# A second layer's value projection of the past tile, moved from the heads' loop into the linear attention, with its weights loaded twice

## The chip, the cores and the metric

One Trainium2 chip, all 8 cores, no exchange between them. The metric is the device time of one execution, in microseconds, of the slowest core.

## What is computed

A block with x of shape (4, 256, 256), float32: `x = x + 0.5 ffn(layernorm(x))`, then `x = x + gla(layernorm(x))`, then `x = x + 0.5 ffn(layernorm(x))` with the same ffn weights. Cut to what matters:

```python
def ffn(x):                                   # S = 256 tokens, D = 256, H = 16 heads of 128
    h = rmsnorm(x, ln1_w)
    q, k, v = h @ wq, h @ wk, h @ wv          # each (S, 16 * 128)
    a = softmax(causal(q k^T / sqrt(128)))    # per head
    x = x + (a v) @ wo
    t = rmsnorm(x, ln2_w)
    return x + routed experts (top 6 of 16, 176 wide) + shared expert (352 wide)

def gla(x):                                   # linear attention, elementwise on 256 channels
    q, k, v = split(x @ W_qkv.T);  q, k = elu(q) + 1, elu(k) + 1
    return (q * cumsum(k * v) / (q * cumsum(k) + eps)) @ W_out.T * 0.25
```

Core 2b + half works on sequence b: it holds tile 0 (the first 128 tokens, the past tile) and its own tile. The first ffn and the linear attention are done for both tiles. The second ffn has queries for the own tile only, but its attention needs keys and values of both.

## The kernel before

**Numbers in halves.** Products are made from float32 values split in a high and a low half of type fp32r: a product of two split operands is three passes (high by low, high by high, low by high). So each matmul result that is used again is evacuated twice: ACT copies the high half (`v_high`, `qk_high`), DVE subtracts it from PSUM for the low half (`v_low`, `qk_low`). Weights are split the same way: SP loads a piece to `raw`, ACT (or POOL, for pieces in `POOL_ROUNDS`, L441) makes the high half, and POOL alone the low half (L446), strictly in the order `ORDER`. `weight_ready` counts the low halves.

**Pieces and the ring.** The attention's weights are 32 pieces of 128x512: `qk` of a head (16), `wv` and `wo` of a pair of heads (8 each), in a ring of 8 places. SP may run ahead by some nine pieces (STAGING). `SCHEDULE` says at which step ACT rounds a piece; that of qk(j+1) is two steps ahead of its use. Of the second layer, the first 8 pieces are rounded while the first ffn's experts end (parts ("moe", 0, 14 to 17)), and POOL makes their low halves there too, ahead of `past_norm` (the layer norm of tile 0, on POOL).

**The second attention.** `attention(1)` starts with project_qk(0), project_qk(1), scores(0), project_v of the own tile, scores(1), project_qk(2), transpose_probs(0), context(0). Then for j = 2 to 15 PE issues transpose_probs(j-1), scores(j), project_qk(j+1), context(j-1), project_v, project_out(j-2). DVE issues masked_scores(j) (L758), probsT_low(j-1) (L783), normalise(j) (L770, L775), qk_low(j+1) (L740, L748), context_low(j-1) (L790, L793), v_low (L729); ACT issues probsT_high (L539), exponentials (L530), qk_high (L521), context_high (L545), a rounding (L500), v_high (L513). A step's project_v makes pair (j+1)//2, tile (j+1)%2: tile 0 in odd steps, the own tile in even ones. All projections of v use one bank, `v_bank`.

**The gap ahead of it.** After the experts come the own tile's share of the linear attention, then the layer norm of both tiles and their transposes (`transpose_z(3, 0)` and `(3, 1)`, `hT_high(3, t)`). PE has waits there and fills them with `keep_warm(n)`: n matmuls of zeros (L1118). Two past projections are made there already, (pair 0, tile 0) and (pair 1, tile 0); step j = 1 has none (`EARLY_V`).

```python
                    gla_turn(1)
                    keep_warm(2, bank[4])
                    gla_output(1)
                    project_v(1, 0, 0, wait_hT_high(3, 0))
                    keep_warm(12, bank[1])
                    transpose_z(3, 1)
                    project_v(1, 1, 0)
                    keep_warm(1, bank[1])
```

`project_v` is a `product` of 6 matmuls of 256 columns (L1078).

Of the kernel before, what the change touches and what calls it, by code (L numbers as in the profile page):

```python
# [27 lines left out]
P = 128  # L28
# [64 lines left out]
EARLY_V = 1, 1  # L93
# [21 lines left out]
START, POOL_START = 4, 2  # L115

# [29 lines left out]
PARTS = ("start", 0), ("att", 0), ("moe", 0), ("att", 1), ("moe", 1)  # L146
# [31 lines left out]
def program(nc, x_in, att_in, gu_in, dn_in, ln_in, ident_in, mask_in, sums_in, out):  # L178
    ctx = ExitStack()
    with ctx:  # L180
# [22 lines left out]
        work = sb("work", 3584)  # L203
        probs = [work[:, 768 + 384 * s:768 + 384 * s + 384] for s in range(2)]
        tanh_t = [work[:, 1536 + WIDEST * s:1536 + WIDEST * s + WIDEST] for s in range(2)]
        hid_t = [work[:, 2304 + WIDEST * s:2304 + WIDEST * s + WIDEST] for s in range(2)]

        g_kq, g_r = [work[:, 512 * t:512 * t + 512] for t in range(TILES)], work[:, 1024:1536]
        g_kv, g_den = work[:, 3072:3328], work[:, 3328:3584]
# [6 lines left out]
        ident, mask = sb("ident", P), sb("mask", 384)  # L216

        sums_raw, sums = work[:, 3072:3072 + 2 * P], sb("sums", 2 * P, F32R)
        lnw = sb("lnw", 2 * DC)
        stats, mv = sb("stats", TILES * 6), sb("mv", TILES * 2)  # L220
# [27 lines left out]
        v_bank = bank[5][:, 0:256]  # L248
        ctx_bank = bank[6][:, 0:S]
# [17 lines left out]
        def att_place(L, kind, n):  # L267
            return ring_place(ATT_PIECES * L + ATT_ORDER.index((kind, n)))
# [15 lines left out]
        def place(piece):  # L284
            return {"att": att_place, "moe": moe_place, "gla": gla_place}[piece[0]](*piece[1:])
# [17 lines left out]
        centre_ready = sem("centre_ready")  # L303
        past_stats, pool_step, z_past_ready = sem("past_stats"), sem("pool_step"), sem("z_past_ready")
# [39 lines left out]
        def v_made(L, p, t):  # L344

            early = {(0, 0): 0, (1, 0): 1, (0, 1): 2}
            return H * L + (early.get((p, t), 2 * p + t) if L else 2 * p + t)

        def v_made_both(L, p):
            return max(v_made(L, p, t) for t in range(TILES)) + 1  # L350
# [5 lines left out]
        def wait_for_place(eng, piece):  # L356

            if piece[0] == "gla":
                eng.wait_ge(wo_done, H)
            elif piece[0] == "att":  # L360
                r = ATT_PIECES * piece[1] + ATT_ORDER.index(piece[2:])
                if r < RING:
                    return
                if r < ATT_PIECES + RING and piece[1]:
                    eng.wait_ge(down_done, piece_units(0, ROLLED[-1]) + 1)
                    return
                L, old = divmod(r - RING, ATT_PIECES)
                kind, n = ATT_ORDER[old]
                if kind == "qk":
                    eng.wait_ge(qk_done, H * L + n + 1)  # L370
                elif kind == "wv":
                    eng.wait_ge(v_done, v_made_both(L, n))
                else:
                    eng.wait_ge(wo_done, H * L + 2 * n + 2)
            elif piece[2] in ROLLED:
                n = ROLL_ORDER.index(piece[2:])
                if n < ROLL:
                    eng.wait_ge(wo_done, H * piece[1] + H)
                else:
                    g, part = ROLL_ORDER[n - ROLL]  # L380
                    eng.wait_ge((gate_done, up_done, down_done)[part], piece_units(piece[1], g) + 1)
# [52 lines left out]
        def _(pool):  # L434
# [38 lines left out]
            next_at = POSITION[SCHEDULE[min(w for w in SCHEDULE if w[:2] == ("att", 1))][0]]  # L473
# [8 lines left out]
        def _(act):  # L482
# [25 lines left out]
            nc.scalar.activation(ss[:, 0:1], lnw[:, 0:1], ACT.Exp)  # L508

            def v_high(L, p, t):  # L510
                act.wait_ge(v_done, v_made(L, p, t) + 1)
                a = 512 * (p % 2) + 256 * t
                nc.scalar.activation(Vh[:, a:a + 256], v_bank, ACT.Copy).then_inc(v_hi, 1)  # L513

            def attention(L):
# [33 lines left out]
                if L == 0:  # L549
                    v_high(L, 0, 0)  # L550
                qk_high(1)
                round_weights("att", L, -1)
                exponentials(0)
                v_high(L, 0, 1)
                exponentials(1)
                round_weights("att", L, 0)
                for j in range(1, H + 1):
# [8 lines left out]
                    if j + 1 < H and (L, j) != EARLY_V:  # L566
# [57 lines left out]
            for L in range(2):  # L624
# [31 lines left out]
                if L == 0:  # L656
# [5 lines left out]
                    v_high(1, 0, 0)  # L662
                    hT_high(3, 1)
                    v_high(1, 1, 0)
# [3 lines left out]
        def _(dve):  # L668
# [63 lines left out]
            def attention(L):  # L732
# [71 lines left out]
                for j in range(1, H + 1):  # L804
# [9 lines left out]
                    if j + 1 < H and (L, j) != EARLY_V:  # L814
# [185 lines left out]
            for L in range(2):  # L1000
# [39 lines left out]
                if L == 0:  # L1040
# [19 lines left out]
                    v_low(1, 0, 0)  # L1060
                    hT_low(3, 1)
                    v_low(1, 1, 0)
# [5 lines left out]
        def _(pe):  # L1068
# [78 lines left out]

            def attention(L):
# [45 lines left out]
                def context(j):  # L1194
# [5 lines left out]
                    pe.wait_ge(v_ready, v_made_both(L, p))  # L1200
                    after(pe, ctx_ready, g)
                    def values(t): return part((Vh, Vl), 512 * (p % 2) + 256 * t + HD * (j % 2), HD)
# [27 lines left out]
                if L == 0:  # L1230
                    project_v(L, 0, 0)
                project_qk(1)
                scores(0)
                project_v(L, 0, 1)
                scores(1)
# [5 lines left out]
                for j in range(2, H):  # L1241
# [6 lines left out]
                    context(j - 1)  # L1248
                    if j + 1 < H:
                        project_v(L, (j + 1) // 2, (j + 1) % 2)  # L1250
# [116 lines left out]
            for L in range(2):  # L1367
# [32 lines left out]
                if L == 0:  # L1400
# [8 lines left out]
                    keep_warm(8, bank[4])  # L1409
                    gla_turn(1)  # L1410
# [76 lines left out]
```

## Time and profile before

| | us |
|---|---|
| median of 3 runs | 268.43 |
| lowest and highest | 268.22, 271.48 |
| the profiled execution | 267.91 |
| its span on the slowest core (core 6) | 266.1 |
| spans of the 8 cores | 263.2 to 266.1 |
| PE, DVE, ACT, POOL busy | 253.3, 197.8, 157.9, 171.1 |

Core 6's profile is the one read here. The profiled execution's own time is 1.8 us more than its span. Busy PE includes the zeros of `keep_warm`, and the ends of matmuls are modelled, so a full PE is not proof that it sets the pace. The granted TensorE clock is at 2.4 GHz (1.00) from 20 us on.

### The profile page before, as it was taken

To read this page: it belongs to the slowest core of one execution; us is meant where nothing else is said; L and a number is where in the kernel's file an instruction comes from. 1 tells how busy PE (TensorE), PEld (TensorE's weight loads), DVE (VectorE), ACT (ScalarE), POOL (GpSimd) and SP (SyncE) were. 2 spreads that over 40 slices of the span, in tenths; PEclk is the share of its full clock that TensorE was granted. 3 is DMA by queue.
4 is the path that set the end of the run, shared out by engine and by line. 5 is a ranking of instruction groups with operands and counts; after the bars stand their busy time and mean duration, and the time that the engine had idled before them with its cause. 6 is when DMAs were issued, how large, how long until landed. Compare 5 with 4: busy or idle time off the path is not lost.

```text
span 266.1 us, 5565 instructions; the slowest of 8 cores (263.2 to 266.1 us)
## 1 busy us (share of the span) xinstructions
PE 253.3 (95%) x1843; PEld 231.6 (87%) x1847; DVE 197.8 (74%) x704; ACT 157.9 (59%) x405; POOL 171.1 (64%) x142
## 2 busy tenths in 40 slices
PE   8699999999998989999999998989999999999995
PEld 2397999999997679999999984588999999599995
DVE  4558888787877599555488988668888888578553
ACT  1549868787855467665547724136677776265551
POOL 1637899999965079999415825021999996067550
PEclk9799999999999999999999999999999999999999
DMA  5954558676454136686522330000455435223000
GB/s 129 299 160 134 151 150 227 174 190 175 117 159 127 67 118 154 184 226 171 177 81 80 120 121 0 2 11 28 120 159 160 118 121 154 87 60 118 2 0 20
DMA packets 16011, 32.29 MB, mean 121 GB/s; under 512 B 1904, under 2 KB 2672, under 8 KB 15984
## 3 DMA queue, kind: packets, MB, share of 16 engines
q1 hardware_dynamic: 15264, 31.41, 41.0%
q10 hardware_dynamic: 720, 0.53, 0.7%
q8 instruction: 15, 0.25, 0.4%
q14 instruction: 12, 0.10, 0.1%
HBM read 31.80 MB, written 0.13 MB: 120 GB/s over the span
## 4 chain that ended last, share of the span: by engine, by line
PE 60%; DVE 24%; ACT 7%; DMA 3%; issue 2%; POOL 2%; ACTq 0%; DVEq 0%
PE bank L1078 40%; PE bank L1223 5%; ACT bank L530 4%; PE bank L1179 4%; DVE QK L740 3%; PE bank L1286 3%; DVE work L775 3%; DMA lnw<-ln_dram 3%; PE bank L1118 2%; PE bank L1190 2%; DVE bank L758 2%; DVE Vl L729 2%; DVE Cl L793 2%; PE bank L1095 2%; DVE work L856 2%
## 5 line engine op out<-in xcount | busy, mean ns | idle before, releaser
L446 POOL TENSOR_TENSOR ring_l<-raw,ring_h 128x512 fp32r<-128x512 f32 (+1 forms) x82 | 115.3, 1421 | 56.3 <-ACT ring_h L500 54.8
L500 ACT ACTIVATE ring_h<-raw 128x512 fp32r<-128x512 f32 (+1 forms) x67 | 45.2, 693 | 0.0
L1078 PE MATMUL bank<-ring_h,hT 128*128 128x256 f32 (+1 forms) x200 | 35.9, 301 | 0.0
L530 ACT ACTIVATE bank<-bank,nmax 128x256 f32<-128x256 f32 (+1 forms) x48 | 19.7, 410 | 25.7 <-DVE nmax L758 25.7
L849 DVE SCALAR_TENSOR_TENSOR work<-work,bank 128x192 f32<-128x192 f32 (+2 forms) x54 | 15.7, 332 | 20.3 <-ACT work L585 20.2
L446 POOL TENSOR_TENSOR kept_l<-raw,kept_h 128x768 fp32r<-128x768 f32 (+3 forms) x18 | 29.8, 1663 | 0.7
L1078 PEld LDWEIGHTS bank<-ring_h,hT 128*128 128x128 f32 x200 | 30.2, 189 | 0.0
L1078 PE MATMUL bank<-hT,ring_h 128*128 128x256 f32 x192 | 28.7, 286 | 0.0
L1078 PE MATMUL bank<-kept_h,hT 128*128 128x384 f32 (+3 forms) x144 | 28.2, 317 | 0.0
L1118 PE MATMUL bank<-zeros 128*128 128x512 bf16 x81 | 24.8, 436 | 1.4 <-DVE zeros L982 1.2
L1078 PEld LDWEIGHTS bank<-hT,ring_h 128*128 128x128 f32 x192 | 25.8, 195 | 0.0
L1179 PE MATMUL bank<-QK 128*128 128x128 f32 (+1 forms) x144 | 24.9, 298 | 0.2 <-DVE QK L748 0.2
L1078 PEld LDWEIGHTS bank<-kept_h,hT 128*128 128x128 f32 x144 | 23.5, 188 | 0.0
L740 DVE TENSOR_TENSOR QK<-bank,QK 128x512 fp32r<-128x512 f32 (+2 forms) x48 | 20.7, 460 | 3.3 <-ACT QK L521 3.3
L1078 PE MATMUL bank<-ring_l,hT 128*128 128x256 f32 (+1 forms) x100 | 22.3, 304 | 0.9 <-DVE Vl L729 0.9
L592 ACT ACTIVATE PT<-bank 128x384 fp32r<-128x384 f32 (+1 forms) x27 | 12.6, 466 | 16.9 <-PE bank L1286 16.8
L585 ACT ACTIVATE work<-bank,half_rstd 128x384 f32<-128x384 f32 (+2 forms) x27 | 14.8, 553 | 12.5 <-PE bank L1078 11.4
L441 POOL TENSOR_SCALAR ring_h<-raw 128x512 fp32r<-128x512 f32 x15 | 9.4, 626 | 17.4 <-PE bank L1078 11.2
L775 DVE TENSOR_SCALAR work<-bank,rinv 128x256 f32<-128x256 f32 (+1 forms) x48 | 19.6, 436 | 1.1
L521 ACT ACTIVATE QK<-bank 128x512 fp32r<-128x512 f32 (+1 forms) x32 | 17.4, 544 | 5.1 <-PE bank L1078 5.0
L1078 PE MATMUL bank<-hT,ring_l 128*128 128x256 f32 x96 | 19.9, 288 | 0.0
L758 DVE CUSTOM_DVE_ANT_0 bank<-bank,mask 128x256 f32<-128x256 f32 (+1 forms) x48 | 17.7, 396 | 2.7 <-PE bank L1179 2.6
(161 smaller groups left out, 614.6 us busy)
## 6 DMA issues: line engine op xcount, KB each, us to landing
raw<-att_dram SPq DMA_DIRECT2D x68, 256.0 KB, 3.1
raw<-gu_dram SPq DMA_DIRECT2D x18, 384.0 KB, 3.4
raw<-dn_dram SPq DMA_DIRECT2D x10, 384.0 KB, 3.3
raw<-gu_dram SPq DMA_DIRECT2D x4, 256.0 KB, 3.0
raw<-dn_dram SPq DMA_DIRECT2D x2, 256.0 KB, 3.5
raw<-gu_dram SPq DMA_DIRECT2D x1, 368.0 KB, 3.8
raw<-gu_dram SPq DMA_DIRECT2D x1, 352.0 KB, 6.0
mask<-mask_dram ACTq DMA_DIRECT2D x1, 192.0 KB, 7.7
```

The source lines that it names most:

```text
L446: nc.gpsimd.tensor_tensor(lo, raw_place(n), hi.bitcast(F32), ALU.subtract)\
L500: nc.scalar.activation(place(piece)[0], raw_place(n), ACT.Copy).then_inc(act_rounded, 1)
L521: nc.scalar.activation(QKh[:, 512 * (g % 2):512 * (g % 2) + qkn], qk_bank(g)[:, 0:qkn], ACT.Copy).then_inc(qk_hi, 1)
L530: last = nc.scalar.activation(score_bank(g)[:, a:b], score_bank(g)[:, a:b], ACT.Exp, bias=nmax[:, q:q + 1], scale=-1.0, accum_out=rsum[:, ...
L585: nc.scalar.activation(tanh_t[u % 2][:, 0:width(u)], gate_bank(u), ACT.Tanh, scale=half_rstd[:, t:t + 1])\
L740: return v.tensor_tensor(QKl[:, a + o:a + o + n], qk_bank(g)[:, o:o + n], QKh[:, a + o:a + o + n].bitcast(F32), ALU.subtract)
L758: return v.tensor_tensor_reduce(out=score_bank(g)[:, a:b], in0=score_bank(g)[:, a:b], in1=added[:, a:b], scale=-SCALE, scalar=3.0e38, op0= ...
L775: last = v.tensor_scalar(probs[g % 2][:, a:b], score_bank(g)[:, a:b], rinv[:, q:q + 1], None, ALU.mult)
L849: made = [wrote(v.scalar_tensor_tensor(tanh_t[u % 2][:, o], tanh_t[u % 2][:, o], 1.0, gate_bank(u)[:, o], ALU.add, ALU.mult)) for o in halves]
L1078: last = nc.tensor.matmul(o, a, b, start=start and n == 0, stop=stop and n == len(hi + lo) - 1, skip_group_check=not (start and stop))
L1118: nc.tensor.matmul(idle[:, :], zeros[:, 0:P], zeros[:, :], start=True, stop=True)
L1179: last = nc.tensor.matmul(score_bank(g)[:, a:a + keys], part(qk, P * m, P)[q], part(qk, qn, keys)[k], start=n == 0, stop=q == 1, skip_grou ...
```

## The change

Seven of the eight past projections of the second layer are made in the gap, the eighth in the head of `attention(1)`; in the loop only the own tile's stay. Their weights, the eight `wv` pieces, are rounded into the ring as pieces `("past", p)` where the first 8 pieces of the layer were, and loaded a second time for the own tile. The layer's first three pieces (qk0, wv0, qk1) are rounded wholly by POOL, in the new part ("gap", 1); the next ones, qk2 and wv1, by ACT inside `attention(1)`, and wv pieces of the loop move from POOL to ACT. The low half of a past v isn't made by DVE: PE adds the product of minus identity and the high half to the bank, and ACT copies what is left. Four banks are used in turn. The values stay in places of their own.

```diff
+GAP_PIECES = 3
+PAST_V_BEFORE = 5
+PAST_V_AFTER = [0, 0, 0, 0, 1, 2, 5, 6]
@@ weight_schedule
-                where = ("moe", 0, 14 + n // 2) if n < RING else at[piece]
+                where = ("gap", 1, 0) if n < GAP_PIECES else at[piece]
+    for p in range(PAIRS):
+        plan.setdefault(("moe", 0, 14 + p // 2), []).append(("past", p))
@@ POOL_ROUNDS
-               | {p for w in SCHEDULE if w[:2] == ("att", 1) for p in SCHEDULE[w] if p[2] in ("wv", "wo")})
+               | set(SCHEDULE["gap", 1, 0])
+               | {p for w in SCHEDULE if w[:2] == ("att", 1) for p in SCHEDULE[w] if p[2] == "wo"})
@@ the place of a second-layer piece in the ring
+                if r < RING:
+                    after(eng, past_v_done, L * (r + 1))
                     return
@@ banks
+        def past_v_bank(p): return bank[(5, 6, 0, 1, 5, 6, 5, 6)[p]][:, 0:256]
@@ ACT, ahead of everything
             nc.scalar.activation(ss[:, 0:1], lnw[:, 0:1], ACT.Exp)
+            nc.scalar.activation(minus[:, :], ident[:, :], ACT.Copy, scale=-1.0).then_inc(minus_ready, 1)
+            def past_v_high(p):
+                act.wait_ge(past_v_done, p + 1)
+                nc.scalar.activation(past_v[p][0], past_v_bank(p), ACT.Copy).then_inc(past_v_hi, 1)
+            def past_v_low(p):
+                act.wait_ge(past_v_rest, p + 1)
+                nc.scalar.activation(past_v[p][1], past_v_bank(p), ACT.Copy).then_inc(past_v_ready, 1)
@@ ACT, attention(1)
                 qk_high(0)
+                    past_v_low(PAIRS - 2)
                 qk_high(1)
+                    past_v_high(PAIRS - 1)
                 round_weights("att", L, -1)
                 exponentials(0)
                 v_high(L, 0, 1)
+                    past_v_low(PAIRS - 1)
                 exponentials(1)
@@ ACT, gap
                     gla_output_high(1)
-                    v_high(1, 0, 0)
+                    past_v_high(0)
+                    for p in range(1, PAST_V_BEFORE):
+                        past_v_high(p)
+                        past_v_low(p - 1)
                     hT_high(3, 1)
-                    v_high(1, 1, 0)
+                    for p in range(PAST_V_BEFORE, PAIRS - 1):
+                        past_v_high(p)
+                        past_v_low(p - 1)
@@ DVE, gap
-                    v_low(1, 0, 0)
                     hT_low(3, 1)
-                    v_low(1, 1, 0)
@@ PE
+            def project_past_v(p, rest=None):
+                w = weights("past", p)
+                product(past_v_bank(p), [(hT(c, 0, P), part(w, 256 * c, 256)) for c in range(DC)], stop=False,
+                        rest=rest).then_inc(past_v_done, 1)
+            def past_v_less_high(p):
+                pe.wait_ge(past_v_hi, p + 1)
+                nc.tensor.matmul(past_v_bank(p), minus[:, :], past_v[p][0], start=False, stop=True,
+                                 skip_group_check=True).then_inc(past_v_rest, 1)
@@ PE, attention(1)
                 project_qk(0)
+                    past_v_less_high(PAIRS - 2)
                 project_qk(1)
+                    pe.wait_ge(past_v_ready, PAIRS - 2)
+                    project_past_v(PAIRS - 1)
                 scores(0)
+                after(pe, past_v_ready, L * (PAIRS - 1))
                 project_v(L, 0, 1)
+                    past_v_less_high(PAIRS - 1)
                 scores(1)
@@ the loop, on PE, ACT and DVE: project_v, v_high and v_low of the second layer only for the own tile
+                    if j + 1 < H and (L == 0 or (j + 1) % 2 == OWN):
@@ PE, gap
                     gla_turn(1)
-                    keep_warm(2, bank[4])
+                    project_past_v(0, wait_hT_high(3, 0))
                     gla_output(1)
-                    project_v(1, 0, 0, wait_hT_high(3, 0))
-                    keep_warm(12, bank[1])
+                    for p in range(1, PAST_V_BEFORE):
+                        after(pe, past_v_ready, PAST_V_AFTER[p])
+                        project_past_v(p)
+                        past_v_less_high(p - 1)
+                    keep_warm(1, bank[2])
                     transpose_z(3, 1)
-                    project_v(1, 1, 0)
-                    keep_warm(1, bank[1])
+                    for p in range(PAST_V_BEFORE, PAIRS - 1):
+                        after(pe, past_v_ready, PAST_V_AFTER[p])
+                        project_past_v(p)
+                        past_v_less_high(p - 1)
```

The rest of the diff moves scratch tiles (`work` is split, `moe_work` takes a part) so that the past values find room.

## Rows read from the trace of the kernel before

**Rows 1.** Busy time by stretch; (x) is the count of instructions.
```profile
core 6: us, PE busy (x) PEld busy (x) DVE busy (x) ACT busy (x) POOL busy (x), PEclk, DMA share, GB/s
163.00:174.40 11.40, 9.48 (x52) 5.34 (x53) 8.58 (x28) 2.08 (x7) 1.73 (x3) 1.00 0.01 1
...
190.20:226.50 36.30, 36.10 (x305) 35.87 (x304) 31.61 (x122) 25.84 (x75) 32.24 (x31) 1.00 0.51 148
```

**Rows 2.** Timeline of DVE, one step: start, us, engine, line, operation.
```profile
196.82 0.42 DVE L758 CUSTOM_DVE_ANT_0 bank<-bank,mask 128x256 f32<-128x256 f32 x1
...
197.94 0.16 DVE L770 RECIPROCAL rinv<-rsum 128x1 f32<-128x1 f32 x1 [0.35 <-ACT bank L530]
...
199.07 0.28 DVE L748 TENSOR_TENSOR QK<-bank,QK 128x128 fp32r<-128x128 f32 x1
...
199.78 0.41 DVE L729 TENSOR_TENSOR Vl<-bank,Vh 128x256 fp32r<-128x256 f32 x1
200.11 0.42 DVE L758 CUSTOM_DVE_ANT_0 bank<-bank,mask 128x256 f32<-128x256 f32 x1
```

**Rows 3.** Timeline of PE, the same step.
```profile
198.81 0.28 PE L1223 MATMUL bank<-ring_l,Ch 128*128 128x256 f32 x1
198.93 0.28 PE L1223 MATMUL bank<-ring_h,Ch 128*128 128x256 f32 x1
...
199.30 0.60 PE L1179 MATMUL bank<-QK 128*128 128x256 f32 x3
```

**Rows 4.** Timeline of all engines, the third head's scores (j = 2).
```profile
182.11 0.80 PE L1179 MATMUL bank<-QK 128*128 128x256 f32 x3
...
183.02 0.42 DVE L758 CUSTOM_DVE_ANT_0 bank<-bank,mask 128x256 f32<-128x256 f32 x1
```

**Rows 5.** Timeline of PE, gap and head of the second attention.
```profile
167.89 0.48 PE L1078 MATMUL bank<-Vl,Ch 128*128 128x256 f32 x2
...
169.40 2.76 PE L1118 MATMUL bank<-zeros 128*128 128x512 bf16 x12
172.23 0.44 PE L1132 MATMUL bank<-ident,Z 128*128 128x128 f32 x2
173.59 0.47 PE L1078 MATMUL bank<-ring_l,hT 128*128 128x256 f32 x2 [0.92 <-DVE Vl L729]
...
175.76 0.34 PE L1089 MATMUL bank<-hT,ring_l 128*128 128x128 f32 x2
...
178.88 0.34 PE L1089 MATMUL bank<-hT,ring_l 128*128 128x128 f32 x2
...
180.26 0.44 PE L1190 MATMUL bank<-ident,work 128*128 128x128 f32 x2
```

**Rows 6.** Timeline of ACT, gap and first steps.
```profile
172.70 0.63 ACT L489 ACTIVATE hT<-bank,lnw 128x128 fp32r<-128x128 f32 x2 [2.73 <-PE bank L1132]
...
184.76 0.62 ACT L500 ACTIVATE ring_h<-raw 128x512 fp32r<-128x512 f32 x1
185.31 0.39 ACT L513 ACTIVATE Vh<-bank 128x256 fp32r<-128x256 f32 x1
```

**Rows 7.** Timeline of POOL, around the start of the loop.
```profile
176.10 0.62 POOL L441 TENSOR_SCALAR ring_h<-raw 128x512 fp32r<-128x512 f32 x1 [11.16 <-PE bank L1078]
176.80 1.28 POOL L446 TENSOR_TENSOR ring_l<-raw,ring_h 128x512 fp32r<-128x512 f32 x1
185.47 1.29 POOL L446 TENSOR_TENSOR ring_l<-raw,ring_h 128x512 fp32r<-128x512 f32 x1 [7.38 <-ACT ring_h L500]
```

**Rows 8.** Timeline of ACT, start of the kernel.
```profile
8.86 1.08 ACT L619 ACTIVATE Z<-X,shift,scales 128x256 f32<-128x256 f32 x2
```

**Rows 9.** Timelines of the gap and of step j = 3, DVE and POOL.
```profile
171.76 0.41 DVE L707 TENSOR_SCALAR Z<-X,mv,scales 128x256 f32<-128x256 f32 x1
...
188.76 1.29 POOL L446 TENSOR_TENSOR ring_l<-raw,ring_h 128x512 fp32r<-128x512 f32 x1
...
189.60 0.59 DVE L707 TENSOR_SCALAR Y<-X,mv,scales 128x256 f32<-128x256 f32 x1
```

More of the change, by code:

```diff
@@ L143, in weight_schedule @@
     return plan
-PARTS = ("start", 0), ("att", 0), ("moe", 0), ("att", 1), ("moe", 1)
+PARTS = ("start", 0), ("att", 0), ("moe", 0), ("gap", 1), ("att", 1), ("moe", 1)
 SCHEDULE = weight_schedule()
@@ L202, in program @@
         Ch, Cl = sb("Ch", 2 * S, F32R), sb("Cl", 2 * S, F32R)
[L203 to L209, printed above, removed]
+        with nc.sbuf_tensor("past_pairs", [P, 2048], F32R) as past_pairs:
+            pass
+        moe_work = sb("moe_work", 2048)
+        work = sb("work", 1536)
+        probs = [work[:, 256 + 384 * s:256 + 384 * s + 384] for s in range(2)]
+        tanh_t = [moe_work[:, 512 + WIDEST * s:512 + WIDEST * s + WIDEST] for s in range(2)]
+        hid_t = [moe_work[:, 1280 + WIDEST * s:1280 + WIDEST * s + WIDEST] for s in range(2)]
+        g_kq, g_r = [moe_work[:, 0:512], work[:, 0:512]], work[:, 512:1024]
+        g_kv, g_den = work[:, 1024:1280], work[:, 1280:1536]
         g_num = g_kv
@@ L216, in program @@
         ident, mask = sb("ident", P), sb("mask", 384)
-        sums_raw, sums = work[:, 3072:3072 + 2 * P], sb("sums", 2 * P, F32R)
+        minus = sb("minus", P, F32R)
+        sums_raw, sums = work[:, 1024:1024 + 2 * P], sb("sums", 2 * P, F32R)
         lnw = sb("lnw", 2 * DC)
+        past_v = [[past_pairs[:, 512 * n + 256 * k:512 * n + 256 * k + 256] for k in range(2)] for n in range(4)]
+        past_v += [[a[:, 256 * n:256 * n + 256] for a in (GKh, GKl)] for n in range(2)]
+        past_v += [[a[:, 512 * n:512 * n + 256] for a in (Vh, Vl)] for n in range(2)]
         stats, mv = sb("stats", TILES * 6), sb("mv", TILES * 2)
@@ L284, in place @@
         def place(piece):
-            return {"att": att_place, "moe": moe_place, "gla": gla_place}[piece[0]](*piece[1:])
+            return {"att": att_place, "moe": moe_place, "gla": gla_place, "past": ring_place}[piece[0]](*piece[1:])
         def raw_place(n):
@@ L344, in v_made @@
         def v_made(L, p, t):
-            early = {(0, 0): 0, (1, 0): 1, (0, 1): 2}
-            return H * L + (early.get((p, t), 2 * p + t) if L else 2 * p + t)
+            return H + p if L else 2 * p + t
         def v_made_both(L, p):
-            return max(v_made(L, p, t) for t in range(TILES)) + 1
+            return v_made(L, p, OWN) + 1
         def rounded_before(n, by_pool):
@@ L359, in wait_for_place @@
                 eng.wait_ge(wo_done, H)
+            elif piece[0] == "past":
+                eng.wait_ge(down_done, piece_units(0, ROLLED[-1]) + 1)
             elif piece[0] == "att":
[L361 removed]
+                L, r = piece[1], ATT_ORDER.index(piece[2:])
                 if r < RING:
+                    after(eng, past_v_done, L * (r + 1))
                     return
[L364 to L368, printed above, removed]
+                kind, n = ATT_ORDER[r - RING]
                 if kind == "qk":
@@ L420, in _ @@
                     source = att_in[ATT_ORDER.index(piece[2:])]
+                elif piece[0] == "past":
+                    source = att_in[ATT_ORDER.index(("wv", piece[1]))]
                 elif piece[0] == "gla":
@@ L472, in _ @@
             gla_k_low()
-            next_at = POSITION[SCHEDULE[min(w for w in SCHEDULE if w[:2] == ("att", 1))][0]]
+            next_at = POSITION[SCHEDULE["gap", 1, 0][0]]
             for n in range(past_at, next_at):
@@ L1200, in context, with values @@
                     pe.wait_ge(v_ready, v_made_both(L, p))
+                    after(pe, past_v_ready, L * PAIRS)
                     after(pe, ctx_ready, g)
-                    def values(t): return part((Vh, Vl), 512 * (p % 2) + 256 * t + HD * (j % 2), HD)
+                    def values(t):
+                        if L == 1 and t != OWN:
+                            return part(past_v[p], HD * (j % 2), HD)
+                        return part((Vh, Vl), 512 * (p % 2) + 256 * t + HD * (j % 2), HD)
                     def pt(a, n): return part((PTh, PTl), 384 * (g % 2) + a, n)
@@ L1248, in attention @@
                     context(j - 1)
+                    if j + 1 < H and (L == 0 or (j + 1) % 2 == OWN):
+                        project_v(L, (j + 1) // 2, (j + 1) % 2)
                     if j + 1 < H:
-                        project_v(L, (j + 1) // 2, (j + 1) % 2)
                         project_out(j - 2)
```

16 lines of the change are left out of this document (12 added, 4 removed).

## The prediction

> **What bounds the kernel now.** I read the busy time by stage first. The stretch that the change touches has two parts. In the linear attention and behind it (163 to 174.4 us) no engine is full, and PE spends half its matmuls on zeros; there a chain of short DVE, ACT and PE steps sets the pace. In the second attention's loop (190.2 to 226.5) PE is busy 36.1 of 36.3 us, POOL 32.2 and DVE 31.6 [rows 1]. So PE looks like the bound of the loop. The DVE's own list corrects that [rows 2]: from L758 of one head (196.82) to L758 of the next (200.11) it has a single gap, 0.35 us, and that one is ACT's exponential, which itself waits for L758. The loop is closed without PE: 3.29 us. PE's step is as full: a 128x256 matmul starts every 0.12 us [rows 3], and its 305 matmuls in 36.3 us, 28 a step, leave no gap [rows 1]. Two chains of equal length run side by side. Shortening one alone gives little; what the change gives must be read from where both get shorter.
>
> A number used often below: the third score matmul starts at about 199.54 and is over at 199.30 + 0.60 = 199.90 [rows 3], and DVE begins on the scores at 200.11, because it is still at L729, begun at 199.78 and holding the engine 0.33 us [rows 2].
>
> **The loop, part by part.** Six of the 14 full steps (odd j, 3 to 13) lose one project_v, v_high and v_low.
> PE: 6 matmuls by 0.12 = 0.71 us less in such a step, 4.3 us in all [rows 3].
> DVE: L729 costs 0.33 from start to start [rows 2]; 6 by 0.33 = 2.0 us less.
> But the two meet in scores. These wait for L748, which ends at 199.07 + 0.28 = 199.35 [rows 2], and finish 0.55 later, at 199.90. In the third head, where DVE did wait for the scores, it began 0.11 after their end: 182.11 + 0.80 = 182.91, then 183.02 [rows 4]. So without L729 the next L758 starts at about 200.0, not at 199.78: the step gains 0.11, not 0.33. Only the step j = 3, where the residual's L707 already fills DVE up to 190.2 us [rows 9], keeps its 0.33. Sum: 0.33 + 5 x 0.11 = 0.9 us gained. Bounds: 4.3 (PE alone sets the pace) and 0 (the freed slot is eaten). I take 0.9, since rows 2 and 3 show the path through the scores directly.
> ACT gets a rounding of wv instead of v_high in these steps: 0.55 from start to start in place of about 0.3 for a copy of 0.39 [rows 6]. ACT has its slack just there (it waits for L758 each step), so nothing. If that cover were gone, it would cost 0.3 a step.
> POOL now rounds a high half for wo alone: per two steps four low halves and one high half, 4 x 1.3 + 0.7 = 5.9 us instead of 6.6 [rows 7], against a loop of 6.5. It is relieved, but it has lost its head start: before, eight of the layer's pieces lay ready when the loop began, now three.
>
> **The stretch ahead of the loop.** Seven of eight past projections go here, each 6 matmuls plus one with minus identity, 0.84 us on PE, and two activations on ACT. They stand where PE multiplied zeros, so most cost nothing; the cover is the DVE chain of the norm, 168.9 to 172.2, in which before only keep_warm(12) ran.
> (a) project_past_v(0) (0.71) replaces keep_warm(2) (2 x 0.23) ahead of gla_output(1), whose first matmul stood at 167.89 [rows 5] and waited in part for ACT's halves, not for the zeros. It moves by about 0.04.
> (b) Past 1 to 4: gla_output's six matmuls behind 167.93 end near 168.7; four times 0.84 gives 172.1, one keep_warm makes 172.3; the transposes stood at 172.23 [rows 5]. Plus 0.07, which contains (a). ACT keeps up with two copies per 0.84 us.
> (c) POOL rounds qk0, wv0 and qk1 wholly, 0.7 + 1.3 = 2.0 us each [rows 7], from 168.1 on, when past 0 frees the ring. It was idle there. DVE's centring L707 in the same chain took 0.41 with POOL idle, and the same instruction 0.59 at 189.60, when POOL was in an operation that ended at 188.76 + 1.29 = 190.05 [rows 9]. I take 0.1. Bounds: 0, and one whole POOL operation, 1.3.
> (d) Behind the transposes: past 5 (0.71) and the subtraction of 4 run at once. Past 6 waits for past_v_ready 5, thus for ACT's low half of 4, which is queued behind hT_high(3,1) (172.77 + 0.63 = 173.4 [rows 6]) and the high half of 5 (0.3) and takes 0.39: 174.1 for past 6, and 0.84 later, at 174.93, project_qk(0). Before, project_qk(1) stood at 175.76 [rows 5] and the ten matmuls ahead of it need 1.2, so project_qk(0) in effect began at 174.57; the stall on v_low (0.92 [rows 5]) is gone, so the net cost is 0.36. Queued behind this wait is all of the second attention.
> (e) The head of attention: subtraction 6 (0.12), past 7 (0.71) and subtraction 7 (0.12) stand on PE ahead of scores(1): 0.95 more, of which 0.4 falls in the wait on L748 that stood ahead of scores(0). ACT gets a low half, the high half of 7, and two roundings (qk2 and wv1, 0.54 each), all ahead of exponentials(0). In order: project_qk(0) from 174.93, the subtraction, project_qk(1) from 176.2, past 7 from 177.4, its result at 178.3, ACT's copy of it, then qk2 from 178.6 to 179.2 (0.62); POOL's low half 0.1 later, 1.29 long [rows 6, 7], to 180.6. project_qk(2) started at 178.88 [rows 5] with its weights ready long before; now it starts at 180.6, and 1.2 later, at 181.8, come the transposes that stood at 180.26 [rows 5]: 1.54 late. This contains (b) and (d). Everything up to the third head shifts by it; the exponentials are late too, but less. I bound it by the PE work alone, 0.7, and by another piece of ACT and POOL in the row (0.62 + 1.29), 3.4.
> (f) The start: `minus` is one more activation, put right between the one that the load of lnw released and Z at 8.86 [rows 8]. A 128-column copy; its nearest row is Z itself, two for 1.08. I take 0.3; bounds 0 and 0.5.
> (g) SP gets 8 more loads of 256 KB. DMA is nearly idle in the gap (share 0.01) and half used in the loop [rows 1]. POOL has no piece left from 164.9 to 176.1 (11.16 idle) [rows 7], so the staging is free by then and holds the layer's first nine pieces ahead of the gap. Nothing.
>
> **The sum.** 267.91 (the profiled execution: span 266.1 and 1.8 around it) + 0.3 + 0.1 + 1.54 - 0.9 = 268.95. The median of the runs is 0.5 above the profiled time, so 269.4 is what I expect as a median. About 2% (5.4 us) is what a measurement tells from no change, so this is no change, with a lean to slower.
>
> The Trainium skill, "SBUF - State Buffer", section "Who interferes with whom", says that VectorE in a two-port mode and GpSimd exclude each other for a whole instruction, and that the one issued later stands still. Row 189.60 agrees: it ended 0.14 after POOL did. By that rule (c) hangs on the phase: POOL's low half of wv0 would run from 170.87 to 172.15 and the centring at 171.76 would wait for its end, near 0.1; were the operations half a slot later, 1.2.
>
> **Rivals.**
> R1, the loop follows PE: 4.3 us go and the head costs 2: 265.6 + 0.5 = 266.1. For it: PE without a gap in rows 1. Against: the closed DVE chain. Chance 0.06.
> R2, DVE follows freely: the scores come early enough for 0.33 each, 2.0 us, and the head's weights are hidden better (0.8): 267.1 + 0.5 = 267.5. For it: PE gets 0.7 us ahead in each odd step. Against: scores need L748. Chance 0.18.
> R3, the pieces are too late: without its head start POOL feeds each of the first steps just in time. qk4 needs POOL's fifth low half by 187.6, and I make it 186.5. If ACT reaches qk2 over 1.1 us later than I think, j = 3 to 5 wait too; POOL catches up only 0.5 us per two steps. Price 1 to 3 us more: 271.5. It is slower than 2% only if the waits go on through the loop, 14 by 0.4 = 5.6: 275. For it: three ready pieces instead of eight, and ACT's order. Against: POOL's 5.9 to 6.5. Chance 0.16, of it 0.03 beyond 2%.
> R4, the port: POOL's rounding, now beside the norm's chain, holds the centring for nearly a whole operation, 1.2 us: 270.6. Chance 0.1. The page named above is the rule for it.
> The forecast, 268.6 to 270.3, has 0.5. R1 and the tail of R3 are left out of the range: 267.0 to 271.8. Faster by over 2%: 0.01; slower by over 2%: 0.03; within: 0.96.
>
> **What the changed profile would show.** Right: L758 to L758 3.29 where v stays and about 3.18 where it went; PE with short gaps in the odd steps; the transposes of Z near 172.6 (0.3 from the start included); PE waiting ahead of project_qk(2) for POOL; the first probabilities' transposes about 1.9 later than before, the end of the loop about 1.0 later. Wrong: odd steps of 2.96 or of 2.6; PE waits on POOL within the loop; an L707 of over 1 us in the gap; project_qk(2) without a wait. The forecast is most open at (e), where it hangs on the order of eight short ACT instructions.

## The result, and the profile after

| | before | after |
|---|---|---|
| median, lowest, highest | 268.25, 268.19, 271.48 (6 runs) | 270.5, 269.24, 284.94 (6 runs) |
| ratio | | 1.0059 [1.0032, 1.0087] |
| profiled execution, its span | 267.91, 266.1 (core 6) | 269.24, 267.5 (core 2) |
| PE, DVE, ACT, POOL busy | 253.3, 197.8, 157.9, 171.1 | 252.9, 196.3, 165.6, 179.3 |
| DMA | 16011 packets, 32.29 MB | 17163 packets, 34.38 MB |

The kernel is slower by 0.6%: 1.6 us, between 0.9 and 2.3. Two of the changed kernel's six executions, the two longest, were disturbed and are left out of the ratio; the other four have a median of 269.85 us. Forecast were 269.4 us and 1.0 us more than before: no change that a measurement of 2% could tell, with a lean to slower. The time lies in the stated range, but the sum behind it was too small, by 1.0 us in the stretch that it speaks of, as the trace shows.

The stretches that answer to [rows 1], on core 2:
```profile
core 2: us, PE busy (x) PEld busy (x) DVE busy (x) ACT busy (x) POOL busy (x), PEclk, DMA share, GB/s
162.70:174.10 11.40, 10.00 (x68) 7.71 (x69) 8.61 (x29) 5.37 (x17) 7.46 (x9) 1.00 0.17 47
189.90:226.20 36.30, 34.32 (x271) 32.31 (x272) 31.01 (x116) 26.69 (x74) 31.22 (x28) 1.00 0.55 158
```
The projections have gone into the gap (68 matmuls for 52) and out of the loop (271 for 305), and POOL now works in the gap: 7.46 us for 1.73. The granted clock is 1.00 in both, as before.

Busy time doesn't say where 1.7 us went. Landmarks do. The norm chain of the gap starts when PE transposes the past tile's Z, and from there to the transposes of Y, behind the second attention, cores 0, 2 and 6 of each kernel of this study agree to 0.07 us; more than that they differ only ahead of it. All times are counted from there (t0): first core 6 of before, then core 2 of after.
```profile
164.99 0.44 PE L1132 MATMUL bank<-ident,Z 128*128 128x128 f32 x2 [0.80 <-POOL Z L462]
...
232.12 0.44 PE L1132 MATMUL bank<-ident,Y 128*128 128x128 f32 x2
```
```profile
164.71 0.44 PE L1166 MATMUL bank<-ident,Z 128*128 128x128 f32 x2 [0.71 <-POOL Z L478]
...
233.52 0.44 PE L1166 MATMUL bank<-ident,Y 128*128 128x128 f32 x2
```
The last row of each is the transposes of Y: t0 + 67.13 before, t0 + 68.81 after. The table has the medians of cores 0, 2 and 6, which are 67.08 and 68.81: +1.73 us. Lines of the experiments are core 2's unless another is named.

| from t0, us | before | after | difference | forecast |
|---|---|---|---|---|
| transposes of the own tile's Z | 7.24 | 7.44 | +0.20 | +0.17 |
| scores of head 0 read by DVE | 13.41 | 14.21 | +0.80 | |
| transposes of the first probabilities | 15.27 | 17.26 | +1.99 | +1.64 |
| scores of head 2 | 18.02 | 19.95 | +1.93 | +1.64 |
| step 2 to 3 | 3.29 | 3.29 | 0 | 0 |
| step 3 to 4 | 3.91 | 4.27 | +0.36 | -0.33 |
| step 5 to 6 | 3.29 | 3.35 | +0.06 | -0.11 |
| steps 7, 9, 11, 13, each | 3.29 | 3.12 | -0.17 | -0.11 |
| even steps from 4 on, each | 3.29 | 3.30 | +0.01 | 0 |
| transposes of Y | 67.08 | 68.81 | +1.73 | +0.76 |

A step here runs from L794 of one head to L794 of the next (L758 before). The full steps by DVE's timeline, for [rows 2]:
```profile
198.89 0.43 DVE L794 CUSTOM_DVE_ANT_0 bank<-bank,mask 128x256 f32<-128x256 f32 x1
...
201.86 0.41 DVE L765 TENSOR_TENSOR Vl<-bank,Vh 128x256 fp32r<-128x256 f32 x1
202.19 0.42 DVE L794 CUSTOM_DVE_ANT_0 bank<-bank,mask 128x256 f32<-128x256 f32 x1
...
204.44 0.28 DVE L784 TENSOR_TENSOR QK<-bank,QK 128x128 fp32r<-128x128 f32 x1
...
205.31 0.43 DVE L794 CUSTOM_DVE_ANT_0 bank<-bank,mask 128x256 f32<-128x256 f32 x1
```
and PE's, for [rows 3] and [rows 4]:
```profile
201.55 0.60 PE L1224 MATMUL bank<-QK 128*128 128x256 f32 x3
...
204.24 0.36 PE L1224 MATMUL bank<-QK 128*128 128x256 f32 x1
204.77 0.50 PE L1224 MATMUL bank<-QK 128*128 128x256 f32 x2 [0.17 <-DVE QK L784]
```
From 198.89 to 202.19 a v of the own tile is made and the step takes 3.30. From 202.19 to 205.31 there is none: PE is early and waits 0.17 for DVE's L784, the scores end at 204.77 + 0.50 = 205.27, and L794 begins 0.04 later.

PE in the gap and the head, for [rows 5]:
```profile
172.16 0.44 PE L1166 MATMUL bank<-ident,Z 128*128 128x128 f32 x2
...
174.05 0.50 PE L1112 MATMUL bank<-ring_l,hT 128*128 128x256 f32 x2 [0.63 <-ACT GK L538]
...
174.99 0.34 PE L1123 MATMUL bank<-hT,ring_l 128*128 128x128 f32 x2
...
180.69 0.44 PE L1123 MATMUL bank<-hT,ring_l 128*128 128x128 f32 x2 [0.79 <-POOL ring_l L462]
...
181.97 0.38 PE L1235 MATMUL bank<-ident,work 128*128 128x128 f32 x2
```
Two waits: 0.63 us ahead of past 6, on ACT's low half of 4, and 0.79 ahead of project_qk(2), on POOL. The chain of waits says what stood before the second:
```profile
178.38 0.02 ACT Vh L534
...
178.66 0.63 ACT ring_h L516
179.30 0.07 issue
179.37 1.28 POOL ring_l L462
180.65 0.04 issue
180.69 0.44 PE bank L1123 x2
```
ACT copies the high half of past 7 and rounds qk2, then POOL makes the low half, then PE may start. The norm in the gap, for [rows 9], POOL and DVE:
```profile
170.65 1.30 POOL L462 TENSOR_TENSOR ring_l<-raw,ring_h 128x512 fp32r<-128x512 f32 x1
```
```profile
171.48 0.62 DVE L743 TENSOR_SCALAR Z<-X,mv,scales 128x256 f32<-128x256 f32 x1
```
and the residual in step j = 3, also for [rows 9]:
```profile
189.51 3.81 POOL L462 TENSOR_TENSOR ring_l<-raw,ring_h 128x512 fp32r<-128x512 f32 x3
```
```profile
190.91 1.29 DVE L743 TENSOR_SCALAR Y<-X,mv,scales 128x256 f32<-128x256 f32 x1
192.24 0.43 DVE L794 CUSTOM_DVE_ANT_0 bank<-bank,mask 128x256 f32<-128x256 f32 x1
```
L743 takes 0.41 us with POOL idle [rows 9]. Here it takes 1.29. The second of POOL's three operations in a row ends near 189.51 + 2 x 1.27 = 192.05, and L743 ends at 192.20. In the gap POOL's operation ends at 171.95 and L743 at 172.10. Last, the start of the kernel, for [rows 8]:
```profile
8.29 0.20 ACT L524 ACTIVATE ss<-lnw 128x1 f32<-128x1 f32 x1 [3.92 <-DMA lnw<-ln_dram]
8.40 0.29 ACT L525 ACTIVATE minus<-ident 128x128 fp32r<-128x128 f32 x1
8.60 1.08 ACT L650 ACTIVATE Z<-X,shift,scales 128x256 f32<-128x256 f32 x2
```
Z starts 0.31 behind the activation that the load released. The same distance is 0.11 in a kernel without `minus` there (e8_start, below): 0.2 us, ahead of t0 and so not in the table.

### The profile page after: what moved, and what is told of

Read it like the earlier page. It is cut to its first block, busy times and chain, and to the rows that moved or that the text cites. A ratio compares the mean times of both kernels' runs of the same rounds, so it can differ in the third digit from the quotient of the medians.

```text
span 267.5 us, 5600 instructions; the slowest of 8 cores (265.2 to 267.5 us)
## 1 busy us (share of the span) xinstructions
PE 252.9 (95%) x1837; PEld 231.5 (87%) x1841; DVE 196.3 (73%) x696; ACT 165.6 (62%) x424; POOL 179.3 (67%) x148
## 2 busy tenths in 40 slices
DMA packets 17163, 34.38 MB, mean 129 GB/s; under 512 B 2032, under 2 KB 2800, under 8 KB 17136
## 4 chain that ended last, share of the span: by engine, by line
PE 63%; DVE 21%; ACT 8%; DMA 2%; issue 2%; POOL 2%; ACTq 0%; DVEq 0%
PE bank L1112 41%; PE bank L1224 5%; PE bank L1272 4%; ACT bank L555 4%; PE bank L1344 3%; DVE QK L776 3%; DVE work L811 3%; DMA lnw<-ln_dram 2%; DVE bank L794 2%; PE bank L1152 2%; PE bank L1235 2%; PE bank L1129 2%; DVE moe_work L892 1%; PE bank L1166 1%; DVE Cl L829 1%
## 5 line engine op out<-in xcount | busy, mean ns | idle before, releaser
L462 POOL TENSOR_TENSOR ring_l<-raw,ring_h 128x512 fp32r<-128x512 f32 (+1 forms) x90 | 124.9, 1406 | 57.6 <-ACT ring_h L516 56.4
L516 ACT ACTIVATE ring_h<-raw 128x512 fp32r<-128x512 f32 (+1 forms) x77 | 50.8, 684 | 0.0
L885 DVE SCALAR_TENSOR_TENSOR moe_work<-moe_work,bank 128x192 f32<-128x192 f32 (+2 forms) x54 | 15.7, 331 | 20.4 <-ACT moe_work L616 20.3
L1224 PE MATMUL bank<-QK 128*128 128x128 f32 (+1 forms) x144 | 26.2, 301 | 1.0 <-DVE QK L784 1.0
L1152 PE MATMUL bank<-zeros 128*128 128x512 bf16 x67 | 21.4, 446 | 1.4 <-DVE zeros L1018 1.2
L616 ACT ACTIVATE moe_work<-bank,half_rstd 128x384 f32<-128x384 f32 (+2 forms) x27 | 14.8, 553 | 12.5 <-PE bank L1112 11.4
L1224 PEld LDWEIGHTS bank<-QK 128*128 128x128 f32 x144 | 19.4, 190 | 2.4 <-DVE QK L784 2.2
L811 DVE TENSOR_SCALAR work<-bank,rinv 128x256 f32<-128x256 f32 (+1 forms) x48 | 19.6, 437 | 1.4 <-DVE rinv L806 0.3
L794 DVE CUSTOM_DVE_ANT_0 bank<-bank,mask 128x256 f32<-128x256 f32 (+1 forms) x48 | 17.7, 396 | 3.5 <-PE bank L1224 2.9
```

The costliest lines, as they stand in the source:

```text
L462: nc.gpsimd.tensor_tensor(lo, raw_place(n), hi.bitcast(F32), ALU.subtract)\
L516: nc.scalar.activation(place(piece)[0], raw_place(n), ACT.Copy).then_inc(act_rounded, 1)
L616: nc.scalar.activation(tanh_t[u % 2][:, 0:width(u)], gate_bank(u), ACT.Tanh, scale=half_rstd[:, t:t + 1])\
L794: return v.tensor_tensor_reduce(out=score_bank(g)[:, a:b], in0=score_bank(g)[:, a:b], in1=added[:, a:b], scale=-SCALE, scalar=3.0e38, op0= ...
L811: last = v.tensor_scalar(probs[g % 2][:, a:b], score_bank(g)[:, a:b], rinv[:, q:q + 1], None, ALU.mult)
L885: made = [wrote(v.scalar_tensor_tensor(tanh_t[u % 2][:, o], tanh_t[u % 2][:, o], 1.0, gate_bank(u)[:, o], ALU.add, ALU.mult)) for o in halves]
```

## The experiments

### The loop alone, without the gap's work: e1_drop_past

The kernel before, in which projections of the past tile are left out of the second layer's loop and made nowhere (on PE, ACT and DVE).
```diff
-                    if j + 1 < H and (L, j) != EARLY_V:
+                    if j + 1 < H and (L == 0 or (j + 1) % 2 == OWN):
                         v_high(L, (j + 1) // 2, (j + 1) % 2)
```

> The kernel before, with the past tile's value projection of pairs 2 to 7 left out of the loop (the context of those pairs uses stale values; weights are still loaded), so that only the relief of the loop is seen and none of its price. Theory (odd steps are closed over L748, scores, L758): about 0.17 us less in each of 5 odd steps, 3.12 instead of 3.29, and nothing in step 3, where the residual waits for POOL anyway: 0.9 us less than before, ratio 0.997. Rival PE (the loop follows PE): 6 x 0.71 = 4.3 us less, 0.984. Rival DVE (all of v_low's slot comes back): 6 x 0.33 = 2.0 us less, 0.993.

Measured: 267.39 us, ratio 0.9976 [0.9953, 0.9998]. The transposes of Y come 0.79 earlier than before. The steps are 3.12 and 3.30 in turn:
```profile
197.20 0.42 DVE L760 CUSTOM_DVE_ANT_0 bank<-bank,mask 128x256 f32<-128x256 f32 x1
200.31 0.43 DVE L760 CUSTOM_DVE_ANT_0 bank<-bank,mask 128x256 f32<-128x256 f32 x1
203.61 0.43 DVE L760 CUSTOM_DVE_ANT_0 bank<-bank,mask 128x256 f32<-128x256 f32 x1
```
So 0.8 us is all that the loop has to give, with nothing added elsewhere. The prediction's 0.9 came near this by luck, as two errors cancel: five steps give 0.17 each, not 0.11, and step 3 gives nothing instead of 0.33 (3.90 for 3.91). There the residual grew by as much as v_low had freed: it ended at 187.44, 0.15 us behind POOL's operation.
```profile
186.54 0.90 DVE L709 TENSOR_SCALAR Y<-X,mv,scales 128x256 f32<-128x256 f32 x1
```

### One engine at a time: e10_pe_only, e11_dve_only

Rivals R1 and R2 each held one engine for the pace. The first edit takes five of the six matmuls of each past projection from PE and leaves ACT and DVE as they are; the second takes v_low alone from DVE (and PE's waits for it).
```diff
+                if L == 1 and t == 0 and p >= 2:
+                    nc.tensor.matmul(v_bank, hT(0, 0, P)[0], w[0][:, 0:256], start=True, stop=True).then_inc(v_done, 1)
+                    return
```

> The kernel before, with 5 of the 6 matmuls of the past tile's value projection left out for pairs 2 to 7 (wrong values for them), DVE and ACT unchanged. Theory (PE and DVE are two full chains side by side, DVE's closed without PE): the steps stay at 3.29, nothing gained, Y's transposes at 67.1. Rival PE (the loop follows PE): 6 x 0.6 = 3.6 us less.

```diff
-                    if j + 1 < H and (L, j) != EARLY_V:
+                    if j + 1 < H and (L == 0 or (j + 1) % 2 == OWN):
                         v_low(L, (j + 1) // 2, (j + 1) % 2)
```

> The kernel before, with v_low on DVE left out for the past tile of pairs 2 to 7 (the low halves of these are stale), PE and ACT unchanged. Theory: PE's 28 matmuls fill 3.29 us on their own, so the steps stay within 0.03 of 3.29; only with both taken away (the run with the past projections dropped) do they fall to 3.12. Rival DVE (the loop follows DVE): 2.96 in odd steps, 2.0 us less in all.

Measured: with PE relieved all steps stay 3.29, and Y stands at 67.08 as before; PE only waits:
```profile
200.46 0.50 PE L1182 MATMUL bank<-QK 128*128 128x256 f32 x2 [0.17 <-DVE QK L748]
```
With DVE relieved one step is 3.12, the others 3.28 to 3.29, and Y comes 0.14 earlier; now DVE waits, since PE has no room:
```profile
202.14 0.29 DVE L793 TENSOR_TENSOR Cl<-bank,Cl 128x128 fp32r<-128x128 f32 x1
202.67 0.43 DVE L758 CUSTOM_DVE_ANT_0 bank<-bank,mask 128x256 f32<-128x256 f32 x1 [0.24 <-PE bank L1184]
```
Neither engine alone gives more than that one step of 0.17 (single executions: 268.01 and 268.03, beside 268.41 of before, a difference that single executions can't show). Both together give 0.17 in each of five steps (e1). R1 and R2 are refuted, and the two closed chains of equal length are shown.

### Qk2 and wv1 rounded by POOL too: e2_gap5

```diff
-GAP_PIECES = 3
+GAP_PIECES = 5
```

> The changed kernel, with five pieces instead of three rounded wholly by POOL in the gap (qk2 and wv1 too), so that ACT rounds nothing ahead of the first exponentials and PE doesn't wait for qk2. Theory (the head is late because of the weights' chain ACT, POOL, PE): project_qk(2) follows scores(1) at once, 0.9 us less than the changed kernel, 1.0 to 1.2 above the kernel before. Rival (the head is late because of the extra PE work and the low halves): no more than 0.2 less. POOL is busy 4 us longer in the gap.

Measured: 268.83 us, ratio 1.0027 [1.0007, 1.0047]. The wait ahead of project_qk(2) is gone:
```profile
180.72 0.52 PE L1224 MATMUL bank<-QK 128*128 128x256 f32 x3
181.08 0.34 PE L1123 MATMUL bank<-hT,ring_l 128*128 128x128 f32 x2
```
The first probabilities are transposed at t0 + 16.32 instead of 17.26: 0.94 us was the price of ACT's queue and POOL behind it. Y comes 1.41 earlier than in after, which is more. The rest comes from step 3, 3.69 for 4.27, and wasn't forecast: POOL's operations now fall otherwise there, and L743 takes 0.68, not 1.29. It ends 0.16 behind the second of POOL's three in a row.
```profile
191.39 0.68 DVE L743 TENSOR_SCALAR Y<-X,mv,scales 128x256 f32<-128x256 f32 x1
```

### The residual moved out of step 3: e3_residual, e4_before_residual

The residual reads what the norm has made, so it can stand behind the norm in the gap. In after (e3) and in before (e4):
```diff
-                    if j in (2, 3) and j - 2 in QUERY_TILES[L]:
+                    if L == 0 and j in (2, 3):
                         residual(j - 2)
@@
                     rsqrt(layer_norm(1), steps=range(4, 7))
+                    residual(OWN)
```

> The changed kernel, with the residual Y (L743, 1.29 us in step 3 beside POOL's operations) computed ahead of the second attention, where DVE and POOL are both idle. Theory (DVE and POOL exclude each other on it and the whole 1.3 is on the path): step 3 to 4 falls from 4.28 to about 3.2, 1.1 us less than the changed kernel; the moved instruction takes 0.41. Rival (its wait is hidden by the scores): under 0.3 less.

> The kernel before with the same move of the residual, as the control: step 3 to 4 falls from 3.92 to 3.29, 0.6 us less than before, ratio 0.998; by the rival nothing. The difference to the gain of the other kernel (about 0.5) is what POOL's busier schedule adds to this one instruction.

Measured: e3 268.74 us, 1.0017 [0.9994, 1.004], Y 1.37 earlier than in after; e4 268.04 us, 0.9984 [0.9955, 1.0012], Y 0.37 earlier than in before. In e3 the instruction finds POOL idle, and step 3 takes 3.12:
```profile
174.09 0.41 DVE L743 TENSOR_SCALAR Y<-X,mv,scales 128x256 f32<-128x256 f32 x1
...
187.38 0.42 DVE L794 CUSTOM_DVE_ANT_0 bank<-bank,mask 128x256 f32<-128x256 f32 x1
...
190.50 0.43 DVE L794 CUSTOM_DVE_ANT_0 bank<-bank,mask 128x256 f32<-128x256 f32 x1
```
In e4 it does not: 0.74, beside a rounding of POOL that lasts from 175.99 to 176.61, and qk_low(0) queues behind it.
```profile
176.02 0.74 DVE L707 TENSOR_SCALAR Y<-X,mv,scales 128x256 f32<-128x256 f32 x1
```
So of the 0.61 saved in step 3 (3.91 to 3.30) 0.24 is lost in the head. The residual in step 3 is worth 4.27 - 3.12 = 1.15 us in after and 0.61 in before: the same instruction costs the changed kernel 0.5 us more.

### The wait on past_v_ready in the gap: e5_banks

Two more banks for the past values, so that past 6 waits for no low half.
```diff
-PAST_V_AFTER = [0, 0, 0, 0, 1, 2, 5, 6]
+PAST_V_AFTER = [0, 0, 0, 0, 1, 0, 0, 6]
-        def past_v_bank(p): return bank[(5, 6, 0, 1, 5, 6, 5, 6)[p]][:, 0:256]
+        def past_v_bank(p): return bank[(5, 6, 0, 1, 5, 2, 3, 6)[p]][:, 0:256]
```

> The changed kernel, with past projections 5 and 6 in two banks of their own (2 and 3), so that past 6 doesn't wait for ACT's low half of 4, which stands behind hT_high(3,1). Theory (that wait delays everything behind it): project_qk(0) starts 0.85 us earlier, and so does all of the attention: 0.85 less than the changed kernel, 0.7 above the kernel before. Rival (another wait stands right behind it: POOL's third piece of the gap, or the chain of qk2's weights): under 0.3 less.

Measured: the trace follows, and the times can't tell. PE goes on without a wait, and the scores of head 0 stand at t0 + 13.33 instead of 14.21; Y comes 0.85 earlier.
```profile
171.41 0.28 PE L1190 MATMUL bank<-GK,minus 128*128 128x256 f32 x1
171.53 0.40 PE L1112 MATMUL bank<-ring_l,hT 128*128 128x256 f32 x2
```
The four runs have a median of 269.32, ratio 1.0055 [1.0036, 1.0074], about as much above before as the changed kernel itself (1.0059). But the time of the slowest core also holds the stretch ahead of t0, in which the cores differ by up to 2.9 us (t0 from 162.02 to 164.90 here). By the trace e5 should be 0.88 + 0.2 of the start = 1.1 us above before, a ratio of 1.004, and that lies within its interval. So the gain of 0.85 us is shown by the trace alone; the times neither confirm nor refute it.

### Is it the port, and which form of the instruction takes it: e7_odd, e9_psum

In after, the residual of the second layer in two instructions of 255 columns and 1; and, on e3, an unused instruction of the same kind in step 3 that writes to PSUM.
```diff
+                            for a, b in ((D * t, D * t + D - 1), (D * t + D - 1, D * t + D)):
+                                last = v.tensor_scalar(Y[:, a:b], X[:, a:b], mv3[:, t, 0:1], ...
```

```diff
+                link(v.tensor_scalar(bank[3][:, 0:D], cols(X, t), mv3[:, t, 0:1], ...
```

> The changed kernel with the residual made ahead of the attention, and in its old place in step 3 the same instruction once more, its result written to PSUM and not used. Theory (DVE and POOL exclude each other only when both of DVE's ports to SBUF are in use, which needs source and result in SBUF): beside POOL's back-to-back low halves it takes about 0.45 us, and step 3 to 4, 3.12 without it and 4.27 with the SBUF form, is 3.3 to 3.5. Rival (any read of SBUF by DVE waits for POOL): 4.0 to 4.3.

Measured, DVE of e7:
```profile
188.51 1.47 DVE L860 TENSOR_SCALAR Y<-X,mv,scales 128x255 f32<-128x255 f32 x2
```
and of e9, beside POOL's three in a row that began at 188.99:
```profile
190.40 0.54 DVE L755 TENSOR_SCALAR bank<-X,mv,scales 128x256 f32<-128x256 f32 x1
```
The odd width doesn't help, against what was expected: both together still take 1.47 us, the 255 columns alone 1.28, and step 3 grows from 4.27 to 4.46. That Y stays at 68.81 is another effect: a stall in step 5 to 6, told of below, is gone in this kernel. The output in PSUM does help: 0.54 instead of 1.29, with step 3 at 3.53 for 4.27. So it is not the read of SBUF by itself that holds DVE back. Nor is it the write: L811 in after, a `tensor_scalar` of the same size from PSUM to SBUF, takes 0.48 in every step from 2 on, POOL busy or not. What is held is the form with both ends in SBUF. The Trainium skill, "VectorE: DVE Perf Modes", section "What auto-detection actually checks", has the two-port mode where source and destination are in SBUF and their outermost dimensions are both even or equal. 255 by 255 is equal, which agrees with e7, and a PSUM operand rules the mode out, which agrees with e9 and with L811. These are single executions (269.43 and 268.72 us), read by their rows.

### `minus` behind Z: e8_start

```diff
-            nc.scalar.activation(minus[:, :], ident[:, :], ACT.Copy, scale=-1.0).then_inc(minus_ready, 1)
@@
             round_weights("start", 0, 1)
+            nc.scalar.activation(minus[:, :], ident[:, :], ACT.Copy, scale=-1.0).then_inc(minus_ready, 1)
```

> The changed kernel, with minus made after the first weights are rounded, no longer ahead of the first Z. Theory: from the activation that lnw releases to Z 0.11 us as before instead of 0.31, 0.2 us on the path, too little for the times. Rival: Z waits for something else and keeps its place.

Measured by rows: Z 0.11 behind the released activation, for 0.31.
```profile
8.49 0.20 ACT L524 ACTIVATE ss<-lnw 128x1 f32<-128x1 f32 x1 [4.12 <-DMA lnw<-ln_dram]
8.60 1.08 ACT L649 ACTIVATE Z<-X,shift,scales 128x256 f32<-128x256 f32 x2
```
Its one time, 271.83 us, is a single execution's and says nothing about 0.2 us.

### All four remedies: e6_all

The edits of e2, e3, e5 and e8 in one kernel.

> The changed kernel with all mends together: five pieces by POOL in the gap, the residual ahead of the attention, the two banks, and minus made after the first weights are rounded. Theory (the waits add up, as they stand one behind the other): 0.94 + 1.15 + 0.24 + 0.85 + 0.2 = 3.4 less than the changed kernel, from the transposes of the past tile to those of Y 65.6 us instead of 67.1 before; ratio to before 0.994 to 0.996. Rival (they overlap, the PE work in the head sets the pace): at least 1 us of it is missing and the kernel is level with the one before.

Measured: 266.55 us, ratio 0.9956 [0.9935, 0.9976]. From head 1 on the steps are 3.85, 3.29, 3.12, 3.30, 3.12, and so on without an exception, and Y stands at t0 + 65.69: 3.12 earlier than in after and 1.39 earlier than in before.
```profile
190.06 0.42 DVE L794 CUSTOM_DVE_ANT_0 bank<-bank,mask 128x256 f32<-128x256 f32 x1
193.18 0.43 DVE L794 CUSTOM_DVE_ANT_0 bank<-bank,mask 128x256 f32<-128x256 f32 x1
196.48 0.42 DVE L794 CUSTOM_DVE_ANT_0 bank<-bank,mask 128x256 f32<-128x256 f32 x1
```
The residual, now ahead of the attention, finds POOL at work on its five pieces there and takes even longer than in step 3 of after (core 0, beside an operation of POOL from 172.62 to 173.92):
```profile
172.67 1.40 DVE L743 TENSOR_SCALAR Y<-X,mv,scales 128x256 f32<-128x256 f32 x1
```
It costs nothing: DVE has spare time there, and the scores of head 0 stand at t0 + 13.33, as in e5. This is the fastest kernel of the study, 0.4% ahead of before. Against e4, which has the residual moved as well but not the change (Y at t0 + 66.71), the change in this form is worth 1.0 us by the trace.

## Why the prediction was right, and where it was not

The range and the verdict of no change held, since the forecast saw that the loop gives little and that the head costs more. The range of 267.0 to 271.8 was also wide enough to cover a sum that missed 1.0 us between t0 and Y. By its steps, from the table:

**The bound of the loop** (two chains, neither alone): right, by e1, e10 and e11.

**Odd steps, 0.11 each**: too small, 0.17. The path was the one named: scores wait for L784, and end 0.55 behind it, at 205.27. But the 0.11 between the scores' end and L758, taken from the third head [rows 4], is 0.04 in the loop: 199.90 + 0.04 = 199.94 against 200.11 is 0.17. The even steps stay at 3.29 to 3.30.

**Step 3, a gain of 0.33**: wrong in sign, a loss of 0.36. This is the largest miss, 0.69 us, and the step of the argument that failed. The forecast subtracted v_low and kept the residual at its 0.59, which is a duration that held only for POOL's phase in that trace. The end of that instruction is set by the end of POOL's operation. The prediction had this in hand, as it noted that the row at 189.60 ended 0.14 after POOL did: with that end fixed, taking v_low away gives step 3 nothing. In e1 it therefore swallowed the 0.33 whole. In after it came 0.13 behind the start of one of POOL's low halves (190.78, 190.91), had nearly all of it ahead, and took 1.29. The phase decides, not that POOL has three in a row: in e2 it has too, and the instruction took 0.68. It was R4's mechanism, at a place where R4 didn't look: R4 put it in the gap, where it cost 0.2 us (0.62 for 0.41). R3 did not come true: no piece came late, and PE never waited for POOL in the loop. Whether its premise, the lost head start, is what moved POOL's operations in step 3 is not shown.

**(b) and (c), +0.17 at the transposes**: the sum held, +0.20, its split didn't. The transposes begin 0.06 us behind the end of the centring before (172.17, 172.23) and after (172.10, 172.16). So PE's work hid wholly, and (c) cost the 0.2.

**(d), project_qk(0) 0.36 late**: with (c) 0.46 was forecast; it came at t0 + 10.28 for 9.58, 0.70 late. The wait was named, on the low half of 4 behind hT_high. Past 6 began 0.13 later than in the sum, and its seven matmuls took 0.94 behind the wait, not 0.83. **(e), 1.54 by project_qk(2)'s wait for POOL**: the wait is there, of 0.79, but everything is later by the same 0.3 or so: 1.99 at the transposes, 1.93 from head 2 on, for 1.64. Within its bounds of 0.7 and 3.4. By e2 and e5 its two parts are 0.94 and 0.88.

**(f), 0.3**: 0.2. **(g), nothing**: no wait on a load appears on PE or POOL in the gap.

**What is not explained**: step 5 to 6 lasts 3.35, not 3.12. A wait of 0.27 us stands in it that its named releaser doesn't account for:
```profile
196.65 0.16 DVE L806 RECIPROCAL rinv<-rsum 128x1 f32<-128x1 f32 x1 [0.35 <-ACT bank L555]
197.09 0.48 DVE L811 TENSOR_SCALAR work<-bank,rinv 128x256 f32<-128x256 f32 x1 [0.27 <-DVE rinv L806]
```
Elsewhere L811 begins 0.20 behind L806. The stall is in after, e2, e5 and e8, on all cores, and gone in e3, e6, e7 and e9, whose steps 5 to 6 are 3.11 to 3.13. The first four have the same list of DVE instructions, and in each of the others the residual was moved or changed in it; POOL's operations stand alike beside this step in after and in e9, so it isn't their phase. Its cause is open, and the 0.23 us with it.

The account: forecast +1.64 in the head and -0.88 in the loop, measured +1.93 and -0.21, together +1.72. With 0.2 of the start the trace makes 1.9 us; the ratio says 1.6 [0.9, 2.3]. For e1 to e6 too, what the trace gives lies within the interval of the ratio.

## What to carry to other kernels

When two engines run closed chains of equal length, work taken from one is worth next to nothing and work taken from both is worth only what the path between them gives: look for the wait that comes next (here 0.17 of 0.33 on DVE and of 0.71 on PE). Don't carry over the duration of a DVE instruction that works from SBUF to SBUF beside a busy GpSimd: carry over the time at which the GpSimd operation ends, and ask where that moves. And ask whether the engine has spare time there: 1.29 us in step 3 were paid for, 1.40 us ahead of the attention (e6) were not.

## What the runs showed of the hardware

One instruction, `tensor_scalar` of 128x256 f32 from SBUF to SBUF on DVE, took 0.41, 0.59, 0.62, 0.68, 0.74, 0.90, 1.29 and 1.40 us, by when it met a GpSimd operation (one of 1.3 us, for the 0.74 one of 0.62); where it was stretched, it ended 0.14 to 0.16 us behind one of those. With its output in PSUM it took 0.54 beside the same operations, and L811, from PSUM to SBUF, 0.48. The Trainium skill, "SBUF - State Buffer", section "Who interferes with whom", has the rule, an exclusive lock for a whole instruction, and these rows agree with it. What was not expected is its size in a loop with a closed chain, 0.88 us for one instruction (1.29 for 0.41), more than the 0.71 us of matmuls that the change took out of that step.
